# Layer 0 of the first two batches as fp32 matmuls instead of three products of fp16 halves

**Trace summary.** The page is one execution under the profiler, slowest core; times in us unless marked ns, Lnnn a source line. Parts: engine busy times, 40 slices in busy tenths (PEclk is TensorE's granted clock), DMA queues, the critical chain, the costliest instruction groups (busy, mean ns, idle before and its releaser), DMA issues.

```text
span 1592.3 us, 22878 instructions
## 1 busy us (share of the span) xinstructions
PE 1469.2 (92%) x8968; PEld 758.6 (48%) x8968; DVE 700.5 (44%) x1585; ACT 568.0 (36%) x1029; POOL 105.6 (7%) x160
## 2 busy tenths in 40 slices
PE   1257799899999999999999999999999999999999
PEld 1133455455655565555555644444444444444444
DVE  4986665776787677776877640000000000000000
ACT  5566565555564656464656420000000000000000
POOL 0000000011211111111111000000000000000000
PEclk9768999999999999999999999999999999999999
DMA  8113465444654555454545176434333444433441
GB/s 313 64 68 119 159 237 194 156 152 151 209 196 151 164 187 187 148 169 161 200 159 173 74 254 238 128 128 131 124 122 123 126 128 131 124 122 123 125 127 46
DMA packets 91707, 242.51 MB, mean 152 GB/s; under 512 B 12497, under 2 KB 20433, under 8 KB 91345
## 3 DMA queue, kind: packets, MB, share of 16 engines
q1 hardware_dynamic: 81488, 209.58, 38.8%
q0 software_dynamic: 10112, 31.47, 6.5%
HBM read 135.76 MB, written 105.25 MB: 151 GB/s over the span
## 4 chain that ended last, share of the span: by engine, by line
PE 50%; DVE 1%; DMA 1%; ACT 1%; issue 0%; SPq 0%; ACTq 0%; DVEq 0%
PE bank_x L563 15%; PE bank_z L563 13%; PE raw L563 10%; PE bank_y L563 6%; PE ps_ra L499 1%; PE bank_x L517 1%; PE raw L481 1%; PE bank_z L517 1%; PE bank_y L517 1%; DMA out<-out_sb 1%; PE raw L517 1%; ACT wall L847 0%; DVE x_ring L1017 0%; ACT x_ring L678 0%; DVE full L1091 0%
## 5 line engine op out<-in xcount | busy, mean ns | idle before, releaser
L563 PE MATMUL bank_x<-wall,comb 128*128 128x512 f16 x2304 | 521.7, 382 | 11.4 <-ACT out_sb L799 6.6
L563 PE MATMUL bank_z<-wall,comb 128*128 128x512 f16 x1536 | 346.9, 383 | 12.4 <-DVE wall L1162 12.4
L563 PEld LDWEIGHTS bank_x<-wall,comb 128*128 128x128 f16 x2304 | 224.2, 98 | 279.3 <-issue 21.4
L563 PEld LDWEIGHTS bank_z<-wall,comb 128*128 128x128 f16 x1536 | 151.3, 99 | 194.5 <-issue 19.4
L1148 DVE SCALAR_TENSOR_TENSOR out_sb<-bank_z,back,out_sb 128x512 f32<-128x512 f32 x32 | 24.0, 749 | 436.2 <-PE bank_z L517 436.2
L563 PE MATMUL bank_y<-wall,comb 128*128 128x512 f16 x768 | 177.2, 385 | 0.0
L563 PE MATMUL raw<-wall,comb 128*128 128x512 f16 x768 | 171.0, 379 | 2.5 <-ACT out_sb L794 2.5
L690 ACT ACTIVATE x_ring<-x_ring,x_scale 128x512 f16<-128x512 f32 x128 | 88.4, 714 | 104.1 <-DVE x_ring L1017 100.3
L563 PEld LDWEIGHTS raw<-wall,comb 128*128 128x128 f16 x768 | 75.1, 98 | 93.3 <-issue 2.9
L563 PEld LDWEIGHTS bank_y<-wall,comb 128*128 128x128 f16 x768 | 73.4, 99 | 86.8 <-issue 3.2
L499 PE MATMUL ps_ra<-ra_parts,comb 128*128 128x136 f16 x1536 | 100.3, 227 | 11.8 <-DVE comb L1083 6.4
(11 more groups left out here) (158 smaller groups left out, 1224.3 us busy)
## 6 DMA issues: line engine op xcount, KB each, us to landing
x_spill<-comb SPq DMA_DIRECT2D x105, 512.0 KB, 3.2
comb<-x_spill SPq DMA_DIRECT2D x105, 512.0 KB, 3.3
x_ring<-x SPq DMA_DIRECT2D x64, 512.0 KB, 5.7
out<-out_sb SPq DMA_DIRECT2D x111, 256.0 KB, 4.2
w_spill<-wall POOLq DMA_DIRECT2D x112, 128.0 KB, 2.3
wall<-w_spill SPq DMA_DIRECT2D x7, 2048.0 KB, 10.3
wall<-wT SPq DMA_DIRECT2D x8, 1024.0 KB, 11.1
wall<-wT POOLq DMA_DIRECT2D x8, 1024.0 KB, 6.0
```

What stands on the lines that cost most here:

```text
L563: mm = nc.tensor.matmul(into[:], left, tile[:, right * NQ:(right + 1) * NQ], start=(opens and k == 0 and part + right == 0), stop=(k == KH ...
```

**Timings so far.**

- time, median of 3 runs: 1597.1 us (1593.6 to 1598.09)
- the profiled execution: its time, its span: 1594.12 us, 1592.3 us
- TensorE matmul busy: 1469.2 us (92%)
- VectorE busy: 700.5 us (44%)
- ScalarE busy: 568.0 us (36%)
- DMA: 242.51 MB, mean 152 GB/s

**Task.**

```python
def L0(x, condition, weights):            # x: (32, 128, 2048) fp32, weights: (16, 128, 128)
    return jnp.einsum('bct,bcd->bdt', x, weights[condition])

def L1(x, language_ids, W, Wr, A, B):     # W: (2048, 2048), Wr: (8, 2048), A: (8, 16, 2048), B: (8, 2048, 16)
    base = jnp.einsum('btd,od->bto', x, W)
    logits = jnp.einsum('btd,ed->bte', x, Wr)
    logits = logits + (jax.nn.one_hot(language_ids, 8) * 5.0)[:, None, :]
    topw, topi = jax.lax.top_k(logits, 2)
    weights = jax.nn.softmax(topw, axis=-1)
    gates = jnp.sum(jax.nn.one_hot(topi, 8) * weights[..., None], axis=-2)
    h = jnp.einsum('btd,erd->bter', x, A)
    return base + 2.0 * jnp.einsum('bter,bte,eor->bto', h, gates, B)

x = x + L0(x, itok_B_0_15, L0_weights)
x = x + L1(x, itok_B_0_7, W, Wr, A, B)
```

**Change tried.** For batches 0 and 1 (`PLAIN = 2`) layer 0 reads the fp32 words of x and the fp32 sum matrix + identity, made in place by the new `plain_x`, with one fp32 matmul for each tile instead of three fp16 ones; nothing is scaled or split. The maxima of x are still found, and the eviction scales by `DOWN / pair maximum` with ones in place of the batch's own product of scales. `split_x(0)` and `split_x(1)` are gone from ScalarE and VectorE. On ScalarE `split_a1(0)` now comes ahead of `bound(0)` and `bound(1)`. On TensorE three of the four groups of batch 1 move from behind M1 of pair 0 to right behind batch 0. Waits on the loads of x and matrix of batches 2 and 3 are fitted to the words that are still read, and the idle output of `bound_x(2)` goes to units of the ring that are free.

```diff
--- before.py
+++ after.py
@@ -20,6 +20,7 @@
 EXPONENT = 0x7F800000
 LANG_BIAS = 5.0
 SPREAD = 4.0
+PLAIN = 2
 LORA_ROOM = 2.0 ** 16
 
 
@@ -89,6 +90,7 @@
         x_most = sb("x_most", [1, 2], F32)
         x_more = sb("x_more", [1, 2], F32)
         addend = sb("addend", [1, 2], F32)
+        both_ones = sb("both_ones", [P, 2], F32)
         w_most = sb("w_most", [P, 1], F32)
         ids = sb("ids", [P, 2, B], I32)
         lang_f = sb("lang_f", [P, B], F32)
@@ -283,11 +285,15 @@
             def load_matrix(b):
                 if b > 1:
                     sp.wait_ge(wc_made, b - 1)
+                if 2 <= b < PLAIN + 2:
+                    sp.wait_ge(raw_filled, 4 * (b - 1))
                 which = sp.value_load(ids[0:1, 0, b:b + 1], min_val=0, max_val=S - 1)
                 sp.dma_start(wc_in[:, b % 2, :], w0[bass.ds(which, 1), :, :].rearrange("a c t -> (a c) t")
                              ).then_inc(matrix_loaded[b % 2], 16)
 
             def load_x(b):
+                if b == PLAIN + 1:
+                    sp.wait_ge(x_sums_in, 5 * PLAIN + 5)
                 for h in range(2):
                     if b > 1:
                         sp.wait_ge(raw_filled, 4 * (b - 2) + 2 * h + 2)
@@ -470,13 +476,20 @@
             def layer0(b, gs=range(4)):
                 for g in gs:
                     n = 4 * b + g
-                    if g == 0:
-                        pe.wait_ge(wc_low_in, b + 1)
-                    pe.wait_ge(x_low_in, n + 1)
+                    if b < PLAIN:
+                        pe.wait_ge(wc_made, b + 1)
+                        pe.wait_ge(x_loaded[b % 2], 32)
+                    else:
+                        if g == 0:
+                            pe.wait_ge(wc_low_in, b + 1 - PLAIN)
+                        pe.wait_ge(x_low_in, n + 1 - 4 * PLAIN)
                     if n >= 3:
                         bank_freed(*divmod(n - 3, 4))
                     for i in range(4):
-                        k = 4 * g + i
+                        if b < PLAIN:
+                            mm = nc.tensor.matmul(raw[n % 3][:, i * P:(i + 1) * P], x_words(b, g)[:, i * P:(i + 1) * P],
+                                                  wc_in[:, b % 2, :], start=True, stop=True)
+                            continue
                         for left, right in ((0, 0), (0, 1), (1, 0)):
                             mm = nc.tensor.matmul(raw[n % 3][:, i * P:(i + 1) * P],
                                                   x_part(b, g, left)[:, i * P:(i + 1) * P], wc_parts[:, b % 2, right, :],
@@ -613,6 +626,7 @@
             turn_x(1, 0, 0)
             spread_x(1)
             layer0(0)
+            layer0(1, range(3))
             turn_w(0, 2)
             spread_w(0)
             turn_w(1, 2)
@@ -625,7 +639,7 @@
                 product(0, p, M1)
                 if p == 0:
                     turn_x(2, 0, 3)
-                    layer0(1)
+                    layer0(1, range(3, 4))
                     spread_x(2)
                 turn_gated(2 * p)
                 route(2 * p + 1)
@@ -667,14 +681,16 @@
         def _(act):
             def bound_x(b):
                 act.wait_ge(x_loaded[b % 2], 32 * (b // 2) + 32)
-                if b > 1:
-                    act.wait_ge(x_low_in, 4 * b)
+                if b == PLAIN:
+                    act.wait_ge(raw_filled, 4 * b - 4)
+                elif b > 1:
+                    act.wait_ge(x_low_in, 4 * (b - PLAIN))
                 if b > 0:
                     act.wait_ge(x_top_in, b)
                 if b == 1:
                     act.wait_ge(x_sums_in, 5)
                 for i in range(4):
-                    idle = unused[:, i * NQ:(i + 1) * NQ] if b < 2 else x_ring[:, (4 * b + i // 2) % UNITS, :].bitcast(BF16)[:, (i % 2) * NQ:(i % 2 + 1) * NQ]
+                    idle = unused[:, i * NQ:(i + 1) * NQ] if b < 2 else x_ring[:, (4 * b + i // 2 + (6 if b == PLAIN else 0)) % UNITS, :].bitcast(BF16)[:, (i % 2) * NQ:(i % 2 + 1) * NQ]
                     nc.scalar.activation(idle, x_words(b, i), ACT.Abs, accum_out=x_sums[:, i:i + 1]
                                          ).then_inc(x_sums_in, 1)
                 act.wait_ge(matrix_loaded[b % 2], 16 * (b // 2) + 16)
@@ -685,8 +701,8 @@
             def split_x(b):
                 act.wait_ge(x_scale_in, b + 1)
                 for i in range(4):
-                    if 4 * b + i > 1:
-                        act.wait_ge(x_low_in, 4 * b + i - 1)
+                    if 4 * (b - PLAIN) + i > 1:
+                        act.wait_ge(x_low_in, 4 * (b - PLAIN) + i - 1)
                     nc.scalar.activation(x_part(b, i, 0), x_words(b, i), ACT.Copy, scale=x_scale[:, 0:1]
                                          ).then_inc(x_high_in, 1)
 
@@ -849,11 +865,9 @@
 
             bound_x(0)
             bound_x(1)
-            split_x(0)
-            split_x(1)
+            split_a1(0)
             bound(0)
             bound(1)
-            split_a1(0)
             act.wait_ge(w_scale_in, 1)
             nc.scalar.activation(ra_parts[:, :, 0, 0:ER], a_words.rearrange("p (k n) -> p k n", n=ER), ACT.Copy,
                                  scale=w_scale[:, A:A + 1]).then_inc(ra_high_in, 1)
@@ -990,7 +1004,8 @@
                     both, inv = pair_pow[:, 0:1], pair_pow[:, 1:2]
                     step(nc.vector.tensor_reduce(both, x_prod[:], AX.X, ALU.max), x_step)
                     step(nc.vector.reciprocal(inv, both), x_step)
-                    nc.vector.tensor_scalar(evac[:], x_prod[:], inv, DOWN, ALU.mult, ALU.mult).then_inc(evac_in, 1)
+                    nc.vector.tensor_scalar(evac[:], both_ones[:] if b < PLAIN else x_prod[:], inv, DOWN, ALU.mult, ALU.mult
+                                            ).then_inc(evac_in, 1)
                     step(nc.vector.tensor_scalar(unit[:, p:p + 1], both, 1.0 / DOWN, None, ALU.mult), x_step)
                     if p > 0:
                         find_back(p)
@@ -1001,11 +1016,16 @@
                 nc.vector.tensor_scalar(back0[:, p:p + 1], unit[:, p:p + 1], w_pow[:, W0:W0 + 1], 1.0 / TOP,
                                         ALU.mult, ALU.mult).then_inc(back_in, 1)
 
+            def plain_x(b):
+                dve.wait_ge(x_sums_in, 5 * b + 5)
+                dve.wait_ge(matrix_loaded[b % 2], 16)
+                nc.vector.tensor_tensor(wc_in[:, b % 2, :], wc_in[:, b % 2, :], ident[:], ALU.add).then_inc(wc_made, 1)
+
             def split_x(b):
                 dve.wait_ge(x_scale_in, b + 1)
                 dve.wait_ge(matrix_loaded[b % 2], 16 * (b // 2) + 16)
-                if b > 0:
-                    dve.wait_ge(wc_low_in, b)
+                if b > PLAIN:
+                    dve.wait_ge(wc_low_in, b - PLAIN)
                 nc.vector.tensor_tensor(wc[:], wc_in[:, b % 2, :], ident[:], ALU.add).then_inc(wc_made, 1)
                 dve.wait_ge(wc_made, b + 1)
                 if b > 1:
@@ -1013,11 +1033,11 @@
                 nc.vector.tensor_scalar(wc_parts[:, b % 2, 0, :], wc[:], x_scale[:, 1:2], None, ALU.mult
                                         ).then_inc(wc_high_in, 1)
                 for i in range(4):
-                    dve.wait_ge(x_high_in, 4 * b + i + 1)
+                    dve.wait_ge(x_high_in, 4 * (b - PLAIN) + i + 1)
                     nc.vector.scalar_tensor_tensor(x_part(b, i, 1), x_words(b, i), x_scale[:, 0:1], x_part(b, i, 0),
                                                    ALU.mult, ALU.subtract).then_inc(x_low_in, 1)
                     if i == 0:
-                        dve.wait_ge(wc_high_in, b + 1)
+                        dve.wait_ge(wc_high_in, b + 1 - PLAIN)
                         nc.vector.scalar_tensor_tensor(wc_parts[:, b % 2, 1, :], wc[:], x_scale[:, 1:2],
                                                        wc_parts[:, b % 2, 0, :], ALU.mult, ALU.subtract
                                                        ).then_inc(wc_low_in, 1)
@@ -1196,6 +1216,7 @@
 
             for e in range(E):
                 nc.vector.memset(expert_no[:, e:e + 1], float(e))
+            step(nc.vector.memset(both_ones[:], 1.0), w_step)
             nc.vector.memset(addend[:, 0:1], 0.0)
             nc.vector.memset(addend[:, 1:2], 1.0)
             step(nc.vector.memset(w_tops[:], 0.0), w_step)
@@ -1204,17 +1225,17 @@
             top_x(0)
             join_x(0)
             scale_x(0)
-            split_x(0)
+            plain_x(0)
             add_diagonal(0)
             top_x(1)
             join_x(1)
             scale_x(1)
+            plain_x(1)
             dve.wait_ge(a_in, 16)
             nc.vector.tensor_reduce(w_tops[:, A:A + 1], a_words, AX.X, ALU.max, apply_absolute_value=True)
             dve.wait_ge(wr_in, 16)
             nc.vector.tensor_reduce(w_tops[:, WR:WR + 1], wr_words, AX.X, ALU.max, apply_absolute_value=True
                                     ).then_inc(w_tops_in, 1)
-            split_x(1)
             dve.wait_ge(ids_in, 32)
```

**Forecast.** In the first 75 us a chain on VectorE was taken to set the end; moving it up 6.5 us, less about 0.5 for the fp32 group, gave 6 net: from 1597.1 to 1591.0 us, range 1587.0 to 1596.0.

**Effect.** New time over old: 0.9978, so close to no change.

| | before | changed |
|---|---|---|
| median of 15 runs | 1594.3 us (1593.14 to 1598.23) | 1590.61 us (1589.03 to 1594.62) |
| the profiled execution: its time, its span | 1594.12 us, 1592.3 us | 1589.92 us, 1588.1 us |

The ratio is 0.9978, 95% interval 0.9969 to 0.9987: 3.7 us between the medians, inside the band of 0.3%.

The account below looks back on a forecast made before the run.

Parts of the forecast that it names:

- The step on the start of layer 0: Before the second scale, VectorE loses 4.4 us of splitting, less 0.3 for the plain sum: start near 20.4, not 24.35.
- The cost of the fp32 matmuls: Layer 0 before the transpose: 28 fp32 matmuls at 0.43 us (slow clock) or 0.25 (fast), 9 to 12 us.
- The head start: VectorE's chain to the first product: transpose ends at 30 to 33, chain moves up 4.5 to 7.5 us, likeliest 6.5.
- The price of the fp32 group behind the first product: On TensorE, the fp32 group left behind the first product costs about 0.5 us back.
- The step that failed: From 200 us on TensorE is 93% busy, so a head start should be kept: 6 us net.
- The way to the other side: Layer 0: 28 fp32 matmuls need 17 us, transpose at 37.5 again, last group adds 1.7; time 1599; slower had chance 0.05.

**Why the prediction was right in its direction and short of its mechanism.**

**The main cause of the measured outcome.** The first product waits for VectorE's chain on the weight maxima, and in the kernel before that chain started late, at 37.49 us, because a transpose on TensorE stood behind the last group of layer 0, and that group behind ScalarE's eviction. The change lets the chain start at 29.86 and the first product at 66.96 instead of 74.61 us. Of these 7.65 us, 0.6 are given back by the fp32 group behind the first product and 2.75 at pair 4, where TensorE waits for work that hangs on a late load of W. At the end of the profile 4.2 us are left, in the medians 3.7 (1594.3 to 1590.61, ratio 0.9978, interval 0.9969 to 0.9987).

**What freed the chain was room on the lists of ScalarE and VectorE, not faster matmuls.** Layer 0 starts 4.1 us earlier (20.28 instead of 24.36), because VectorE's splits no longer stand ahead of the scale of batch 1. The other 3.5 us come from the wait of 7.43 us for the eviction, which is gone, less the 4 us that the matmuls ahead of the transpose take longer (9.43 instead of 5.46 us, for seven groups instead of four). ScalarE's list is enough for a large part: with only the first evictions moved ahead of two weight bounds, and every matmul of layer 0 still in fp16 halves, the first product starts 4.3 us earlier and the kernel takes 1590.67 us, ratio 0.9976, against 0.9978 for the whole change. With fp32 matmuls and the bounds put back ahead of the evictions nothing is lost (1589.26 us, first product at 66.81): with the halves of the first batches gone, the bounds fit into time in which ScalarE waits for the first group. With all four fp32 groups of batch 1 put back behind the first product nothing is lost either (1588.83 us), so that move was not needed. What fp32 adds is a further lead of about 3 us at the first product, and nearly as much is lost at pair 4. Whether some of it reaches the end is open: the three kernels with fp32 gained 3.7, 6.2 and 6.3 us over the kernel before, the one moved call 4.5, and their intervals overlap.

**The step on the start of layer 0 was right.** The prediction took the splits of the first batch off VectorE and had layer 0 start near 20.4 us instead of 24.35; it started at 20.28.

**The cost of the fp32 matmuls was right.** The estimate was 0.43 us for a tile at the slow clock and 0.25 at the fast one, 9 to 12 us for 28, and the weight maxima transposed at 30 to 33 us. The trace has two records to a tile, 0.213 us apart up to 26.2 us, so 0.43 a tile, and 0.111 apart from 26.4 us on, so 0.22 a tile; all 28 took 9.43 us, and the transpose ended at 29.8. The Trainium skill, FP8 and Floating Point Precision, section TensorE Precision Notes, says that true fp32 takes four passes through the array. By that, 0.43 us should be about four times the 0.112 us of an fp16 matmul of the same shape before (36 in 4.02 us), 0.45: the trace agrees. Against three fp16 products the fp32 form is no saving on TensorE, and the change did not need it to be.

**The head start was a little larger than forecast.** 4.5 to 7.5 us, likeliest 6.5, was said; 7.63 was measured at VectorE. The price of the fp32 group behind the first product was put at 0.5 us and was 0.6, but this agreement is luck: the group's matmuls take 1.55 us against 3.03 for all of batch 1 before, and what costs is a wait of 2.13 us for an eviction, which the prediction did not name. So far the sum would have been 7 us, not 6.

**The step that failed: that a head start is kept because TensorE is 93% busy.** This was read from one row of 100 us that says nothing of who waits for whom in the other 7%; the trace of the kernel before already had TensorE idle for 2.96 us before the product M7 of pair 4, behind a load of W. The lead of 7 us reached that place and left it as 4.1. VectorE waits there for the load; it came later against the rest of the work, so TensorE stood idle for 4.10 us instead of 2.96, and then the first 15 matmuls of M7 took 5.08 us instead of 3.40, with a granted clock of 0.66 in that stretch. The same 15 matmuls took 3.40 us behind 2.77 us of idleness, and 5.83 and 5.82 behind 4.21 and 4.67. The length of the wait does not decide alone: elsewhere the clock fell behind 2.13 us in one trace and not behind 3.04 us in another. The Trainium skill, TensorE: Matmul & The Clock Gate, section Part 1: The HAM clock gate, says that the array's default is the slow clock of 1.2 GHz and that activity brings the 2.4 GHz; the traces agree in that from 190 us on each stretch at the slow clock stands right behind a wait of TensorE. That the loss at pair 4 is no accident of one execution was shown by leaving out that one pair of loads in the changed kernel: 1583.9 us, with no wait and no slow matmuls there, 5.4 us less than a kernel measured beside it that starts like the changed one and has the wait, and 6.7 less than the changed kernel; about 3 us of that the kernel before loses there too. With all such loads left out of both kernels the change was worth 9.3 us (1582.84 to 1573.53) instead of 3.7. In the two profiles of that pair the lead was 9.1 us at the first product, 1.4 of it from a clock that rose earlier in layer 0, and it was not cut at pair 4.

**The number came out near by luck, as two misses met.** 1591.0 us was forecast from 1597.1, the median of three runs, with a gain of 6. The median of fifteen runs of the kernel before is 1594.3, and the gain is 3.7. The forecast was that a gain over 0.3% was likelier (0.62) than one within it (0.33), and the smaller came. The way to the other side, fp32 matmuls at 0.6 us with weight loads not hidden, did not come.

**What stays open.** Why the load lands later in the kernels with fp32 layer 0. The issue of the two pieces, on GpSimd's queue, keeps its place (352.13 against 359.03, the lead of 6.9), but their median time to landing is 8.2 us instead of 6.4. On the other queue the two loads of x were issued within 1.11 us instead of 2.11 (1.11 in all three fp32 kernels with the wait, 2.11 and 2.00 in the two with halves), so they may take the bandwidth earlier; this was only seen together, and not tried. Nor can the runs tell differences under about 2.5 us: by so much the gains of two kernels with the same start and the same loss at pair 4 differed (3.7 and 6.2 us).

**What to carry to other kernels.**

Where a chain waits for an engine, look at what stands ahead of it in that engine's list before making the work itself cheaper: here moving one call gave as much as the whole change, as far as the runs can tell. A head start is not yet a gain: follow the lead of the same product through both traces, and look for the first wait on a load that is issued late and used soon. An idle stretch on TensorE costs its own time and can cost slow matmuls behind it; here 1.1 us more of waiting cost 2.8 in all.

**What the runs showed of the hardware.**

- An fp32 matmul of 128 x 128 x 128 leaves two records and takes 0.43 us at the slow clock and 0.22 at the fast one, weight loads hidden; three fp16 products of the same tile take 0.34 (0.112 each) and 0.18 (48 in 2.84 us in pair 4 of the kernel before).
- The clock of the same fp32 run rose after 3.1 us in one execution and after 6.1 in another, with the same start (20.21 and 20.28 us); that alone moved the first product by 1.4 us. The profile's granted clock shows 1.00 in the slow part of the changed kernel too (29 records in 6.10 us, then 31 in 3.50), so there the spacing of the matmuls tells the clock and not the column:

```profile
20.20:26.30 6.10, 6.10 (x29) 1.00 0.91 276
26.30:29.80 3.50, 3.50 (x31) 1.00 1.06 421
```

- Stretches at the slow clock behind idle time come and go between executions and kernels. Behind the same wait of 2.20 us in pair 7 matmuls ran slow in six of the eight traces and not in two; the clock did not fall behind 3.04 us in one trace and fell behind 2.13 us in another. A stretch cost 1.3 to 2.9 us, a third to three quarters of the measured effect.
